# W_O split head by head into DRAM, and three token tiles of the output projection inside the last attention frame

## Chip, cores and metric

One core of one Trainium2 chip. The metric is the device time of one execution in microseconds. The kernel before takes 1924.18 us, the median of three runs (1923.65 to 1924.56).

## What is computed

One transformer layer, post-norm, 2048 tokens, width 512, 16 heads of 128, FFN width 2048:

```python
q, k, v = (einsum('bpd,hde->bphe', x, W) + b for W, b in ...)       # x: (1, 2048, 512)
scores = where(causal, einsum('bqhe,bkhe->bhqk', q, k) / sqrt(128), -100000)
z = einsum('bkhe,bhqk->bqhe', v, softmax(scores))
x = layernorm(x + einsum('bqhe,hed->bqd', z, W_O) + b_O)
w1q, w2q = ternary(w1), ternary(w2)    # sign(w) where |w| >= 0.7 * mean|w|, else 0
x = layernorm(x + gelu(x @ w1q.T + b1) @ w2q.T + b2)
```

## The kernel before

Every fp32 operand of a product is kept as two halves: hi, a rounded cast (float32r), and lo, what the cast left over. A product a*b is three matmuls into one PSUM bank (hi*hi, hi*lo, lo*hi). Engines run their instructions in order, each with its own program, and meet by semaphores.

**Attention** (`attention_stage`). The work of one head is a list of items with positions (`head_items`), 40 positions per head, for 40 tiles of scores (128 keys by up to 512 queries, in four groups of queries of 4, 8, 12 and 16 tiles). A head's items reach over two frames of 40 positions (`frame`): projections and scores first, exponentials and value products (`pv`) 25 positions later. Each engine walks through the same sorted list and emits what is its own. TensorE: projections (L792 to L794), scores (L823 to L825), value products (L858 to L860), transposes for the maximum and the sum. ScalarE: copies out of PSUM, exp, hi casts (L547, L614). VectorE: running maximum (L700), subtraction (L722), running sum (L736). GpSimd: the low half of the probabilities (L531) and the multiplication of z by the reciprocal sums (L538). SyncE: all loads; it also sends the reciprocals to DRAM and back as a broadcast (L429, L434) and stores each group's z (L439). Beside that, each frame loads one 128x512 block of w1 and one of w2T into one buffer `f_raw` and VectorE sums their absolute values.

There are 17 frames. In the last one (`last_frame`) no new head starts; scores 31 to 39 and the value products of head 15 are left. Into it are put the load of W_O in eight parts of two heads (L999), its casts on ScalarE (L1003) and low halves on VectorE (L1009), the load of z tile 0 (L991), its cast (L1014) and low half (L1018), and the 48 matmuls of token tile 0 of the output projection, one head per 1.3 positions (`fill`, L1163 to L1165).

**Output projection** (`projection_stage`). Sixteen token tiles of 128 tokens, two PSUM banks, written as pairs. For each tile i: SyncE loads z tile i+1 into the one buffer `zt_raw` once the low half of tile i is taken (`load_z`), then the tile's x block, then a block of 1024 columns of w1 or w2 into `f_raw` once the ternary step of the tile before has read it. ScalarE casts z (L1014) and takes a root. VectorE takes z's low half of tile i+1 (L1018), then, for tile i, waits for TensorE, adds the residual (r_t, L1130), bn_stats (L1132), the comparison `below` (L1135), the ternary weights (L1142), the mean and variance, five small operations of `post_norm` and the normalized tile x1_t (L1099), which GpSimd stores to DRAM. GpSimd adds bias to x (L1065).

**FFN** (`ffn_stage`). Four groups of 512 tokens. Its first load of x1 (L1264) is issued before projection tile 15, its transposes come before that tile on TensorE, and its first matmul (L1407) follows that tile.

Of the kernel before, what the change touches and what calls it, by code (L numbers as in the profile page):

```python
# [17 lines left out]
F32 = mybir.dt.float32  # L18
# [6 lines left out]
P = 128  # L25
# [87 lines left out]
def head_items():  # L113
# [149 lines left out]
def attention_stage(nc, sem, sbuf, banks, ident, H, T, DM, DH, xT, wq, wk, wv, bqkv, f1, f2, abs_sums, z_dram, rinv_dram):  # L263
# [6 lines left out]
    WO_PARTS = 8  # L270
# [12 lines left out]
    x_raw = sbuf.over("x_raw", [P, GROUPS, C, BANK], F32, "odd")  # L283
    f_raw = sb("odd", "f_raw", [P, DM])
# [6 lines left out]
    z_raw = sb("q", "z_raw", [P, 2, BANK])  # L291
    vt = sb("q", "vt", [P, BANK])
# [57 lines left out]
    f_summed = sem("f_summed")  # L350

# [11 lines left out]
    bank_ring = [n % SBANKS for n in pair_tiles]  # L363

# [29 lines left out]
    def for_heads(eng, run):  # L394
# [8 lines left out]
        run(Head(None, H), last_frame(H, WO_PARTS))  # L403
# [5 lines left out]
    def sync(sp, wo_load, zt_load):  # L409
# [13 lines left out]
        def run(frame_head, items):  # L423
            for d, it in items:
# [28 lines left out]
                elif kind == "f_load":  # L453
# [4 lines left out]
                    head.wait(sp, f_summed, 2, n)  # L458
# [13 lines left out]
    def gpsimd(pool):  # L472
# [68 lines left out]

        for_heads(pool, run)

    def scalar(act, wo_hi_part, zt_hi_part):
# [21 lines left out]
        def run(frame_head, items):  # L566
            for d, it in items:
                head, kind, n = frame_head.back(d), it[0], it[1] if len(it) > 1 else 0
                if kind == "unit":
# [58 lines left out]
                elif kind == "wo_split":  # L628
# [916 lines left out]
```

## Time and profile before

| what | us |
|---|---|
| median of three runs | 1924.18 |
| the profiled execution | 1924.27 |
| its span, first to last instruction | 1922.6 |
| TensorE busy | 1869.7 |
| VectorE busy | 1576.1 |
| ScalarE busy | 1207.7 |
| GpSimd busy | 983.9 |

The mean granted clock of TensorE is 0.987 of full speed. The busy times are sums over the whole span; all other times below count from the span's start. In the rows, PE is TensorE, PEld its weight loads, DVE is VectorE, ACT ScalarE, POOL GpSimd and SP SyncE; "SPq" is a DMA issue by SyncE.

### The profile page before, as it was taken

The page shows a single profiled execution, that of the slowest core. Times are in us where ns is not written, and L with a number is a line of the kernel's source. Part 1 is how long each engine was busy: PE and PEld are TensorE (multiplying, and loading weights), DVE is VectorE, ACT ScalarE, POOL GpSimd, SP SyncE. Part 2 cuts the span into 40 slices and gives each one's busy share as a digit, 9 for nine tenths or more (in the row PEclk, how much of TensorE's full clock was granted, in tenths as well). Part 3 has the DMA queues.
Part 4 walks back from the last instruction along what each step waited for, and adds up shares of the span by engine and source line. Part 5 has one row for each costly group of instructions (what it writes and reads, how often), then busy time and mean ns, then how long its engine had stood idle before and what let it go on. Part 6 is the DMA issues. An engine that isn't in the chain of part 4 may idle for free.

```text
span 1922.6 us, 33387 instructions
## 1 busy us (share of the span) xinstructions
PE 1869.7 (97%) x9138; PEld 1540.0 (80%) x9138; DVE 1576.1 (82%) x2833; ACT 1207.7 (63%) x2383; POOL 983.9 (51%) x907
## 2 busy tenths in 40 slices
PE   8999999999999999999999999999987699999998
PEld 7888888888888888888888888878875588888886
DVE  5989899999999898989989999889898566645554
ACT  4777777777777777777777777777776112222221
POOL 2556566666666666656556666666656222211110
PEclk9999999999999999999999999999998799999999
DMA  4101111111110111101111111111032555401100
GB/s 131 40 23 51 27 47 34 46 33 51 29 51 23 51 38 36 51 23 51 28 45 39 46 34 50 24 50 29 28 99 61 181 202 186 142 28 44 44 22 23
DMA packets 103047, 107.58 MB, mean 56 GB/s; under 512 B 16608, under 2 KB 73952, under 8 KB 100832
## 3 DMA queue, kind: packets, MB, share of 16 engines
q1 hardware_dynamic: 99872, 100.59, 17.7%
q0 software_dynamic: 1280, 4.20, 0.6%
q8 instruction: 78, 1.28, 0.3%
q10 hardware_dynamic: 1728, 0.79, 0.1%
q14 instruction: 89, 0.73, 0.1%
HBM read 80.25 MB, written 25.30 MB: 55 GB/s over the span
## 4 chain that ended last, share of the span: by engine, by line
PE 92%; DVE 4%; DMA 2%; issue 2%; ACT 1%; POOL 0%; SPq 0%; ACTq 0%; DVEq 0%; POOLq 0%
PE bank L792 9%; PE bank L794 9%; PE bank L793 9%; PE bank L858 7%; PE bank L824 6%; PE bank L825 6%; PE bank L823 6%; PE bank L860 6%; PE bank L859 6%; PE bank L1423 3%; PE bank L1424 3%; PE bank L1163 3%; PE bank L1164 3%; PE bank L1165 3%; PE bank L1407 3%; PE bank L1408 3%
## 5 line engine op out<-in xcount | busy, mean ns | idle before, releaser
L531 POOL TENSOR_TENSOR lo_odd<-p_odd,p_hi 128x512 fp32r<-128x512 f32 (+1 forms) x352 | 395.1, 1135 | 298.1 <-DVE bank L730 117.6
L531 POOL TENSOR_TENSOR lo_even<-p_even,p_hi 128x512 fp32r<-128x512 f32 (+3 forms) x288 | 326.9, 1146 | 228.4 <-ACT p_hi L547 91.4
L792 PE MATMUL bank<-x_hi,w_hi 128*128 128x512 f32 x768 | 320.5, 417 | 3.3 <-DVE x_lo L642 2.5
L700 DVE TENSOR_TENSOR top<-bank,top 128x512 f32<-128x512 f32 (+2 forms) x528 | 308.7, 585 | 10.6 <-ACT p_odd L547 5.0
L794 PE MATMUL bank<-x_hi,w_lo 128*128 128x512 f32 x768 | 302.4, 394 | 0.0
L793 PE MATMUL bank<-x_lo,w_hi 128*128 128x512 f32 x768 | 301.4, 392 | 0.0
L858 PE MATMUL bank<-p_hi,v_hi 128*128 128x512 f32 (+3 forms) x640 | 250.5, 391 | 5.4 <-ACT z_raw L547 2.4
L860 PE MATMUL bank<-p_hi,v_lo 128*128 128x512 f32 (+3 forms) x640 | 234.7, 367 | 0.0
L824 PE MATMUL bank<-q_lo,k_hi 128*128 128x512 f32 (+3 forms) x640 | 233.0, 364 | 0.0
L823 PE MATMUL bank<-q_hi,k_hi 128*128 128x512 f32 (+3 forms) x640 | 232.3, 363 | 0.6 <-DVE top L700 0.6
L825 PE MATMUL bank<-q_hi,k_lo 128*128 128x512 f32 (+3 forms) x640 | 232.8, 364 | 0.0
L722 DVE TENSOR_TENSOR p_odd<-p_odd,bank 128x512 f32<-128x512 f32 (+1 forms) x352 | 210.0, 597 | 24.6 <-PE bank L843 23.6
L614 ACT ACTIVATE p_odd<-p_odd 128x512 f32<-128x512 f32 (+1 forms) x352 | 198.6, 564 | 26.7 <-DVE p_odd L722 26.4
L547 ACT ACTIVATE p_hi<-p_odd 128x512 fp32r<-128x512 f32 (+1 forms) x352 | 199.2, 566 | 4.4 <-PE bank L860 2.7
L547 ACT ACTIVATE p_odd<-bank 128x512 f32<-128x512 f32 (+1 forms) x352 | 185.9, 528 | 24.0 <-PE bank L825 15.1
L722 DVE TENSOR_TENSOR p_even<-p_even,bank 128x512 f32<-128x512 f32 (+3 forms) x288 | 172.9, 600 | 17.8 <-PE bank L843 16.8
L614 ACT ACTIVATE p_even<-p_even 128x512 f32<-128x512 f32 (+3 forms) x288 | 163.6, 568 | 30.0 <-DVE p_even L722 29.7
L736 DVE TENSOR_TENSOR bank<-bank,p_odd 128x512 f32<-128x512 f32 (+1 forms) x280 | 165.1, 590 | 9.4 <-ACT p_odd L614 9.0
L794 PEld LDWEIGHTS bank<-x_hi,w_lo 128*128 128x128 f32 x768 | 144.5, 188 | 32.7
L547 ACT ACTIVATE p_even<-bank 128x512 f32<-128x512 f32 (+3 forms) x288 | 153.4, 533 | 25.6 <-PE bank L825 15.0
L547 ACT ACTIVATE p_hi<-p_even 128x512 fp32r<-128x512 f32 (+3 forms) x288 | 164.2, 570 | 2.7 <-PE bank L860 1.1
L792 PEld LDWEIGHTS bank<-x_hi,w_hi 128*128 128x128 f32 x768 | 146.0, 190 | 24.6 <-DVE x_lo L642 2.9
(125 smaller groups left out, 3999.9 us busy)
## 6 DMA issues: line engine op xcount, KB each, us to landing
rinv_all<-rinv_scratch SPq DMA_DIRECT2D x64, 256.0 KB, 4.0
z_scratch<-z_raw SPq DMA_DIRECT2D x64, 256.0 KB, 2.4
zt_raw<-z_scratch SPq DMA_DIRECT2D x16, 1024.0 KB, 4.8
f_raw<-in_w SPq DMA_DIRECT2D x16, 256.0 KB, 4.2
f_raw<-in_w2T SPq DMA_DIRECT2D x16, 256.0 KB, 2.6
wo_raw<-in_wo SPq DMA_DIRECT2D x8, 512.0 KB, 3.3
x_t<-in_x SPq DMA_DIRECT2D x16, 256.0 KB, 4.9
f_raw<-in_w1T SPq DMA_DIRECT2D x8, 512.0 KB, 3.1
```

The lines of the kernel that those rows point to most:

```text
L531: pool.tensor_tensor(slot(s, n, True)[:, 0:w], slot(s, n)[:, 0:w], p_hi[:, n % PRING, 0:w].bitcast(F32), ALU.subtract).then_inc(lo_done, 1)
L547: return nc.scalar.activation(out, src, ACT.Copy)
L614: nc.scalar.activation(s[:, 0:w], s[:, 0:w], ACT.Exp, scale=SCALE).then_inc(exp_done, 1)
L722: dve.tensor_tensor(s[:, 0:w], s[:, 0:w], shift[:, columns(n)], ALU.subtract).then_inc(sub_done, 1)
L792: nc.tensor.matmul(out[:], w_hi[:, col, c, :], x_hi[:, c, blk], start=(c == 0), stop=False)
L793: nc.tensor.matmul(out[:], w_hi[:, col, c, :], x_lo[:, c, blk], start=False, stop=False)
L794: last = nc.tensor.matmul(out[:], w_lo[:, col, c, :], x_hi[:, c, blk], start=False, stop=(c == C - 1))
L823: nc.tensor.matmul(out[:, 0:w], k_hi[:, keys], q_hi[:, g % 2, qs], start=True, stop=False)
L824: nc.tensor.matmul(out[:, 0:w], k_hi[:, keys], q_lo[:, g % 2, qs], start=False, stop=False)
L825: last = nc.tensor.matmul(out[:, 0:w], k_lo[:, keys], q_hi[:, g % 2, qs], start=False, stop=(kt < 4 * g))
L858: nc.tensor.matmul(z_ps[:, cols], v_hi[:, keys], hi, start=(kt == 0), stop=False)
L860: nc.tensor.matmul(z_ps[:, cols], v_lo[:, keys], hi, start=False, stop=end).then_inc(pv_done, 1)
```

## The change

**W_O.** In each normal frame but the first, SyncE loads one head's W_O (128x512, 256 KB) into `f_raw` at position 2.2; ScalarE casts it to `wo_high` at 6.0 (the buffer of `vt`), GpSimd subtracts in place to `wo_low` at 6.9, and SyncE stores both halves to a DRAM tensor `wo_dram` at 8.6. In the last frame ScalarE issues eight loads (`wo_get`) of the halves of two heads each, 1 MB, head 0 excepted, which is split on the spot. The eight two-head splits on ScalarE and VectorE of the last frame go.

**Three tiles in the frame.** Token tiles 0, 1 and 2 are projected in the last frame, head 1 first and head 0 last, from positions 4.1, 15.0 and 25.0, one head per 1.1 positions; the last z step of attention is at position 34.95. Their z is loaded at 1.7, 12.2 and 16.5 and split in quarters of four heads, cast by ScalarE, low halves by GpSimd (eight) or VectorE (four). The sums of |w| are put together at 21.3.

**Projection.** It starts with tile 3 on TensorE, with four PSUM banks in place of two, and is written out without loops. On VectorE the post-processing still covers tiles 0 to 15, and x1_t now lies over attention's z_raw, so VectorE first waits for the last z stores. On SyncE, the order of the loads of a tile is new. The first x1 load of the FFN is issued at i = 12. The FFN's PSUM banks and xt buffers are placed elsewhere.

The diff, cut to its core:

```diff
+    for n, (pos, kind) in enumerate(((2.2, "wo_load"), (6.0, "wo_hi"), (6.9, "wo_lo"), (8.6, "wo_store"))):
+        put(pos, kind)
...
-def last_frame(heads, parts):
-    extra = [(0.2, ("wo_load", 0)), (0.3, ("wo_load", 1)), (0.4, ("zt_load",))]
-    per = heads // parts
-    for n in range(parts):
-        extra.append((3.0 + 2.9 * n, ("wo_split", n)))
-        if n + 2 < parts:
-            extra.append((3.3 + 2.9 * n, ("wo_load", n + 2)))
-    extra.append((10.5, ("zt_split",)))
-    extra += [(12.5 + 1.3 * h, ("fill", h)) for h in range(heads)]
+TAIL_TILES = 3
+PIECES = 4
+WO_LOADS = 8
+PIECE_LO = (("pool", "pool", "pool", "pool"), ("dve", "pool", "dve", "pool"), ("dve", "pool", "dve", "pool"))
+TAIL = dict(wo0=1.8, zt=(1.7, 12.2, 16.5), hi=(3.4, 12.9, 22.0), hstep=1.25, lo=0.05, fill=(4.1, 15.0, 25.0), step=1.1,
+            thr=21.3)
...
+def last_frame(heads):
+    extra = [(0.05 + 0.01 * n, ("wo_get", n)) for n in range(WO_LOADS)]
+    extra += [(0.2, ("wo_raw0",)), (TAIL["wo0"], ("wo_first",)), (0.4, ("bo_load",))]
+    for i in range(TAIL_TILES):
+        extra.append((TAIL["zt"][i], ("zt_load", i)))
+        for n in range(PIECES):
+            extra += [(TAIL["hi"][i] + TAIL["hstep"] * n, ("zp_hi", i, n)),
+                      (TAIL["hi"][i] + TAIL["hstep"] * n + TAIL["lo"], ("zp_lo", i, n))]
+        extra += [(TAIL["fill"][i] + TAIL["step"] * n, ("fill", i, h)) for n, h in enumerate(fill_heads(heads))]
+    extra += [(TAIL["thr"], ("thr",)), (13.0, ("ft_load", 0)), (22.0, ("x_load", 0)), (22.5, ("x_load", 1))]
...
+                    if n == 0:
+                        head.wait(sp, wo_stored, 32, 0)
+                    else:
+                        head.wait(sp, f_summed, 2, n)
                     sp.dma_start(f_raw[:], f_v[n][head.index(), :, :]).then_inc(f_loaded, 16)
                 elif kind == "wo_load":
+                    if frame_head.reg is None and frame_head.add == 0:
+                        continue
+                    head.wait(sp, f_summed, 2, 0)
+                    sp.dma_start(f_raw[:], wo[head.index(), :, :]).then_inc(wo_in, 16)
+                elif kind == "wo_store":
+                    if frame_head.reg is None and frame_head.add == 0:
+                        continue
+                    head.wait(sp, wo_low_ready, 1, 0)
+                    h = head.index()
+                    sp.dma_start(wo_dram[h, 0, :, :], wo_high[:].bitcast(F32)).then_inc(wo_stored, 16)
+                    sp.dma_start(wo_dram[h, 1, :, :], wo_low[:].bitcast(F32)).then_inc(wo_stored, 16)
...
+                elif kind == "zt_load":
                     if n == 0:
-                        sp.wait_ge(unit_full, len(UNITS) * H)
-                    wo_load(sp, n)
-                elif kind == "zt_load":
-                    sp.wait_ge(z_stored[0], 16 * (2 * (H - 1) + 1))
-                    zt_load(sp)
+                        sp.wait_ge(z_stored[0], 16 * (2 * (H - 1) + 1))
+                    elif n == 1:
+                        sp.wait_ge(s_full, NT * H)
+                    else:
+                        ring_drained(sp, range(8))
+                    tail["zt_load"](sp, n)
+                elif kind == "ft_load":
+                    sp.wait_ge(s_full, NT * H)
+                    tail["ft_load"](sp, n)
+                elif kind == "x_load":
+                    ring_drained(sp, range(8, EVEN))
+                    tail["x_load"](sp, n)
...
+                elif kind == "wo_lo":
+                    if frame_head.reg is None and frame_head.add == 0:
+                        continue
+                    head.wait(pool, wo_high_ready, 1, 0)
+                    pool.tensor_tensor(wo_low[:], f_raw[:], wo_high[:].bitcast(F32), ALU.subtract
+                                       ).then_inc(wo_low_ready, 1)
...
+                elif kind == "zp_lo" and PIECE_LO[n][it[2]] == "pool":
+                    tail["piece_lo"](pool, n, it[2])
...
+                        if g == 0:
+                            head.wait(act, wo_stored, 32, 0)
...
+                elif kind == "wo_hi":
+                    if frame_head.reg is None and frame_head.add == 0:
+                        continue
+                    head.wait(act, vx_full, GROUPS, 0)
+                    head.wait(act, wo_in, 16, 0)
+                    hi_part(wo_high[:], f_raw[:]).then_inc(wo_high_ready, 1)
+                elif kind == "wo_get":
+                    if n == 0:
+                        act.wait_ge(unit_full, len(UNITS) * H)
+                        act.wait_ge(wo_stored, 32 * (H - 1))
+                    tail["wo_get"](act, n)
...
+                elif kind == "zp_hi":
+                    if n == 0 and it[2] == 0:
+                        act.wait_ge(unit_full, len(UNITS) * H)
+                    tail["piece_hi"](act, n, it[2])
...
+                elif kind == "zp_lo" and PIECE_LO[n][it[2]] == "dve":
+                    tail["piece_lo"](dve, n, it[2])
+                elif kind == "thr":
+                    dve.wait_ge(f_summed, 2 * H)
+                    tail["sum_parts"](dve)
...
+                elif kind == "thr":
+                    pe.wait_ge(top_ready, GROUPS * H)
+                    pe.wait_ge(qk_lo, len(QK) * H)
+                    pe.wait_ge(v_lo_ready, GROUPS * H)
+                    tail["sum_total"](pe)
                 elif kind == "fill":
-                    if n == 0:
+                    if n == 0 and it[2] == 1:
+                        pe.wait_ge(v_lo_ready, GROUPS * H)
+                        pe.wait_ge(top_ready, GROUPS * H - 1)
+                    elif n == 1 and it[2] == 1:
                         pe.wait_ge(copied, NT * H)
                         pe.wait_ge(max_done, len(MAXED) * H)
-                    fill(pe, n)
+                    tail["tail_product"](pe, n, it[2])
...
+    def wo_get(act, n):
+        hs = slice(max(1, n * 2), n * 2 + 2)
+        act.dma_start(wo_t[:, hs, :, :].bitcast(F32), wo_dram[hs, :, :, :].rearrange("h s e d -> e h s d")
+                      ).then_inc(wo_loaded[n], 16)
...
+    def zt_load(sp, i):
+        to = place(i)[0] if i < TAIL_TILES else zt_raw
+        if i == TAIL_TILES:
+            sp.wait_ge(out_full, 1)
+        elif i > TAIL_TILES:
+            sp.wait_ge(z_lo_ready, i - TAIL_TILES)
+        if i and i % GROUPS == 0:
+            sp.wait_ge(before["z_stored"][i // GROUPS % 2], 16 * (2 * (H - 1) + i // GROUPS // 2 + 1))
+        sp.dma_start(to[:], z_dram.rearrange("g i e h q -> (g i) e h q")[i, :, :, :]).then_inc(z_loaded, 16)
+    def x_load(sp, i):
+        if i >= 2:
+            sp.wait_ge(xb_ready, i - 1)
+        sp.dma_start(x_t[:, i % 2, :], x_v[i, :, :]).then_inc(x_loaded[i % 2], 16)
+    def ft_load(sp, i):
+        if i:
+            sp.wait_ge(ternary, i)
+        if i % 2 == 0:
+            sp.dma_start(f_raw[:], w1T[i // 2, :, :]).then_inc(f_loaded, 16)
+        else:
+            sp.dma_start(f_raw[:].rearrange("p (a d) -> p a d", d=DM), w2_v[i // 2, :, :, :]).then_inc(f_loaded, 16)
     def sync(sp, before_last):
...
-        load_z(sp, 1, 1)
-        sp.wait_ge(before["z_normed"], before["all_groups"])
-        sp.wait_ge(before["f_summed"], 2 * H)
-        def pair(it, least, before_last=None):
-            for p in range(2):
-                if p == 1 and before_last:
-                    before_last()
-                i = it * 2 + p
-                if isinstance(it, int) and i == 1:
-                    for s in before["z_stored"]:
-                        sp.wait_ge(s, before["stores"])
-                if not (isinstance(it, int) and i in (0, TILES - 1)):
-                    load_z(sp, i + 1, 2 * least + p + 1)
-                after(sp, xb_ready, i - 1, 2 * least + p - 1)
-                sp.dma_start(x_t[:, p, :], x_v[i, :, :]).then_inc(x_loaded[p], 16)
-                after(sp, ternary, i, 2 * least + p)
-                if p == 0:
-                    sp.dma_start(f_raw[:], w1T[it, :, :]).then_inc(f_loaded, 16)
-                else:
-                    sp.dma_start(f_raw[:].rearrange("p (a d) -> p a d", d=DM), w2_v[it, :, :, :]
-                                 ).then_inc(f_loaded, 16)
-        for_pairs(sp, pair, before_last)
+        zt_load(sp, TAIL_TILES)
+        for i in range(TILES):
+            if i + 1 < TILES:
+                ft_load(sp, i + 1)
+            if i + 2 < TILES:
+                x_load(sp, i + 2)
+            if TAIL_TILES < i + 2 < TILES:
+                zt_load(sp, i + 2)
+            if i == TILES - 4:
+                before_last()
...
+    def piece_hi(act, i, n):
+        hs = slice(n * HP, (n + 1) * HP)
+        raw, hi, _ = place(i)
+        act.wait_ge(z_loaded, i * 16 + 16)
+        nc.scalar.activation(hi[:, hs, :], raw[:, hs, :], ACT.Copy).then_inc(piece_hi_ready, 1)
+    def piece_lo(eng, i, n):
+        hs = slice(n * HP, (n + 1) * HP)
+        raw, hi, lo = place(i)
+        eng.wait_ge(piece_hi_ready, i * PIECES + n + 1)
+        eng.tensor_tensor(lo[:, hs, :], raw[:, hs, :], hi[:, hs, :].bitcast(F32), ALU.subtract
+                          ).then_inc(piece_lo_ready[PIECE_LO[i][n]], 1)
+    def zt_hi_part(act, i):
+        act.wait_ge(z_loaded, i * 16 + 16)
+        act.wait_ge(out_full, i - 1)
+        nc.scalar.activation(zt_hi[i % 2][:], zt_raw[:], ACT.Copy).then_inc(z_hi_ready, 1)
...
+        for i in range(TILES):
+            if i == TILES - 1:
+                before_last()
+            if TAIL_TILES <= i + 1 < TILES:
+                zt_hi_part(act, i + 1)
+            if i + 1 < TILES:
+                root_of(act, i)
...
+    def zt_lo_part(dve, i):
+        dve.wait_ge(z_hi_ready, i - TAIL_TILES + 1)
+        dve.tensor_tensor(zt_lo[i % 2][:], zt_raw[:], zt_hi[i % 2][:].bitcast(F32), ALU.subtract
+                          ).then_inc(z_lo_ready, 1)
...
+        for s in before["z_stored"]:
+            dve.wait_ge(s, before["stores"])
+        for i in range(TILES):
+            if i == TILES - 1:
+                before_last()
+            if TAIL_TILES <= i + 1 < TILES:
+                zt_lo_part(dve, i + 1)
+            dve.wait_ge(out_full, i + 1)
+            dve.wait_ge(xb_ready, i + 1)
+            if i:
+                dve.wait_ge(x1_ready, i)
+            dve.tensor_tensor(r_t[:], out_ps[i % 4][:], xb_t[:, i % 2, :], ALU.add).then_inc(r_ready, 1)
...
+    def tail_product(pe, i, h):
+        order = fill_heads(H)
+        if i == 0:
+            if h == 0:
+                pe.wait_ge(wo_first_lo_ready, 1)
+            elif h == 1 or h % 2 == 0:
+                pe.wait_ge(wo_loaded[h // 2], 16)
+        if h == 1 or h and h % HP == 0:
+            pe.wait_ge(piece_lo_ready[PIECE_LO[i][h // HP]], lo_rank(i, h // HP))
+        head_product(pe, i, h, h == order[0], h == order[-1])
...
+        for i in range(TAIL_TILES, TILES):
+            if i == TILES - 1:
+                before_last()
+            pe.wait_ge(z_lo_ready, i - TAIL_TILES + 1)
+            if i >= 4:
+                pe.wait_ge(r_ready, i - 3)
+            for h in range(H):
+                head_product(pe, i, h, h == 0, h == H - 1)
```

## Rows read from the trace of the kernel before

**Rows 1.** The page, part 1: busy time of each engine over the span.
```profile
PE 1869.7 (97%) x9138; PEld 1540.0 (80%) x9138; DVE 1576.1 (82%) x2833; ACT 1207.7 (63%) x2383; POOL 983.9 (51%) x907
```

**Rows 2.** Windows: us; then busy us per engine, granted clock (PEclk), DMA share, GB/s.
```profile
1380.00:1400.00 20.00, 20.00 (x95) 16.28 (x95) 17.65 (x32) 14.75 (x30) 10.39 (x10) 1.00 0.05 14
...
1412.50:1486.00 73.50, 59.13 (x243) 45.56 (x241) 67.93 (x104) 55.34 (x100) 50.15 (x39) 0.86 0.30 94
...
1420.00:1430.00 10.00, 7.18 (x36) 5.49 (x35) 9.92 (x17) 7.82 (x17) 4.98 (x5) 1.00 0.79 273
...
1490.00:1500.00 10.00, 0.00 (x0) 0.00 (x0) 0.00 (x0) 0.00 (x0) 1.51 (x1) 0.50 0.65 188
...
1520.00:1560.00 40.00, 40.00 (x178) 32.98 (x177) 28.78 (x50) 8.38 (x8) 11.56 (x8) 1.00 0.51 183
```

**Rows 3.** Timeline of one projection tile, with the r_t start of the tile before.
```profile
1518.41 0.69 DVE L1130 TENSOR_TENSOR r_t<-bank,xb_t 128x512 f32<-128x512 f32 x1 [2.77 <-PE bank L1165]
...
1529.22 0.34 SPq L991 DMA_DIRECT2D zt_raw<-z_scratch  x1
...
1529.29 0.69 DVE L1130 TENSOR_TENSOR r_t<-bank,xb_t 128x512 f32<-128x512 f32 x1 [2.60 <-PE bank L1165]
...
1532.89 0.39 SPq L1049 DMA_DIRECT2D f_raw<-in_w2T  x1
...
1534.01 1.92 ACT L1014 ACTIVATE zt_hi<-zt_raw 128x2048 fp32r<-128x2048 f32 x1 [0.63 <-DMA zt_raw<-z_scratch]
...
1534.48 0.55 DVE L1099 TENSOR_SCALAR x_t<-r_t,mv,small 128x512 f32<-128x512 f32 x1
```

**Rows 4.** Chain that ended last, from the last attention group to projection tile 1.
```profile
1485.18 1.40 DMA rinv_scratch<-rinv
1486.60 3.79 DMA rinv_all<-rinv_scratch
1490.52 1.52 POOL z_raw L538
1492.06 0.39 SPq L439
...
1493.05 7.88 DMA zt_raw<-z_scratch
1501.01 1.92 ACT zt_hi L1014
1502.95 2.30 DVE zt_lo L1018
1505.30 0.79 PE bank L1163
```

**Rows 5.** Chain and timeline at the end of the projection.
```profile
1652.60 0.33 SPq L1047 DMA_DIRECT2D f_raw<-in_w1T  x1
...
1653.03 6.97 DMA x<-x_scratch
...
1672.78 0.39 PE L1407 MATMUL bank<-xt_hi,w_t 128*128 128x512 f32 x1
```

**Rows 6.** Groups of instructions by line, last attention frame (1412.5 to 1492).
```profile
L531 POOL TENSOR_TENSOR lo_odd<-p_odd,p_hi 128x512 fp32r<-128x512 f32 (+3 forms) x24 | 29.4, 1252 | 11.5 <-DVE bank L730 8.5 <-ACT p_hi L547 1.7 <-DVE bank L736 1.2
...
L1009 DVE TENSOR_TENSOR wo_lo<-wo_raw,wo_hi 128x1024 fp32r<-128x1024 f32 x8 | 13.2, 1656 | 0.1
...
L1018 DVE TENSOR_TENSOR zt_lo<-zt_raw,zt_hi 128x2048 fp32r<-128x2048 f32 x1 | 3.3, 3274 | 0.0
```

**Rows 7.** Timeline: SyncE and ScalarE DMA issues (start us, us).
```profile
0.88 0.47 ACTq L551 DMA_DIRECT2D w_raw<-in_wq  x1
...
1422.51 0.34 SPq L991 DMA_DIRECT2D zt_raw<-z_scratch  x1
```

**Rows 8.** The page, part 6: issue, count, size, median us to landing.
```profile
z_scratch<-z_raw SPq DMA_DIRECT2D x64, 256.0 KB, 2.4
zt_raw<-z_scratch SPq DMA_DIRECT2D x16, 1024.0 KB, 4.8
```

More of the change, by code:

```diff
@@ L1054, in gpsimd @@
     def gpsimd(pool):
         pool.wait_ge(bo_loaded, 16)
-        def pair(it, least, before_last=None):
-            for p in range(2):
-                if p == 1 and before_last:
-                    before_last()
-                i = it * 2 + p
-                pool.wait_ge(x_loaded[p], it * 16 + 16)
-                after(pool, r_ready, i - 1, 2 * least + p - 1)
-                pool.tensor_tensor(xb_t[:, p, :], x_t[:, p, :], bo_all[:], ALU.add).then_inc(xb_ready, 1)
-                pool.wait_ge(x1_ready, i + 1)
-                pool.dma_start(x1_v[i, :, :], x1_t[:, p, :]).then_inc(x1_stored[p], 16)
@@ L1077, in scalar @@
     def scalar(act, before_last):
-        act.wait_ge(before["pv_done"], before["all_tiles"])
-        def pair(it, least, before_last=None):
-            for p in range(2):
-                if p == 1 and before_last:
-                    before_last()
-                i = it * 2 + p
-                if not (isinstance(it, int) and i == TILES - 1):
-                    after(act, out_full, i, 2 * least + p)
-                    zt_hi_part(act, i + 1, 1 - p)
-                if not (isinstance(it, int) and i == TILES - 1):
-                    root_of(act, i)
@@ L1096, in finish, with sum_parts @@
+    def sum_parts(dve):
+        dve.tensor_reduce(sums[:], abs_sums[:], AX_X, ALU.add).then_inc(sums_ready, 1)
+    def finish(dve, i):
         post_norm(nc, dve, var, r0, t1, t2, rstd, ln_chain, i * 5, root, root_ready, i + 1)
-        after(dve, x1_stored[p], it * 16, least)
-        dve.tensor_scalar(x1_t[:, p, :], r_t[:], mv[:, 0, 0:1], rstd, ALU.subtract, ALU.mult
+        if i >= 2:
+            dve.wait_ge(x1_stored[i % 2], i // 2 * 16)
+        dve.tensor_scalar(x1_t[:, i % 2, :], r_t[:], mv[:, 0, 0:1], rstd, ALU.subtract, ALU.mult
@@ L1151, in vector @@
-        for_pairs(dve, pair, before_last)
-    def tile_heads(pe, it, p, heads):
-        for h in heads:
-            if isinstance(it, int) and it == 0 and p == 0 and h % HP == 0:
-                pe.wait_ge(wo_lo_ready, h // HP + 1)
-            if isinstance(it, int) and it == 0 and p == 0 and h == 0:
-                pe.wait_ge(z_lo_ready, 1)
-            a_hi, a_lo = zt_hi[p][:, h, :], zt_lo[p][:, h, :]
-            nc.tensor.matmul(out_ps[p][:], a_hi, wo_hi[:, h, :], start=(h == 0), stop=False)
-            nc.tensor.matmul(out_ps[p][:], a_hi, wo_lo[:, h, :], start=False, stop=False)
-            last = nc.tensor.matmul(out_ps[p][:], a_lo, wo_hi[:, h, :], start=False, stop=(h == H - 1))
-            if h == H - 1:
-                last.then_inc(out_full, 1)
@@ L1169, in tensor @@
-    def tensor(pe, before_last):
-        def pair(it, least, before_last=None):
-            for p in range(2):
-                if p == 1 and before_last:
-                    before_last()
-                i = it * 2 + p
-                if isinstance(it, int) and i == 0:
-                    tile_heads(pe, it, p, range(FILL, H))
-                    pe.wait_ge(ones_ready, 1)
-                    pe.wait_ge(sums_ready, 1)
-                    nc.tensor.matmul(sum_ps, ones[:], sums[:], start=True, stop=True).then_inc(total_ready, 1)
-                else:
-                    pe.wait_ge(z_lo_ready, i + 1)
-                    after(pe, r_ready, i - 1, 2 * least + p - 1)
-                    tile_heads(pe, it, p, range(H))
-        for_pairs(pe, pair, before_last)
@@ new lines, in head_product @@
+    def head_product(pe, i, h, first, end):
+        a_hi, a_lo = place(i)[1][:, h, :], place(i)[2][:, h, :]
+        w_hi, w_lo = wo_t[:, h, 0, :], wo_t[:, h, 1, :]
+        nc.tensor.matmul(out_ps[i % 4][:], a_hi, w_hi, start=first, stop=False)
+        nc.tensor.matmul(out_ps[i % 4][:], a_hi, w_lo, start=False, stop=False)
+        last = nc.tensor.matmul(out_ps[i % 4][:], a_lo, w_hi, start=False, stop=end)
+        if end:
+            last.then_inc(out_full, 1)
+    def tail_product(pe, i, h):
+        order = fill_heads(H)
+        if i == 0:
+            if h == 0:
[5 more added lines that the diff above has]
+        head_product(pe, i, h, h == order[0], h == order[-1])
@@ L1487, in _ @@
             def _(sp):
-                attention["sync"](sp, projection["wo_load"], projection["zt_load"])
+                attention["sync"](sp, projection)
                 projection["sync"](sp, lambda: ffn["load_first"](sp))
@@ L1493, in _ @@
             def _(pool):
-                attention["gpsimd"](pool)
+                attention["gpsimd"](pool, projection)
                 projection["gpsimd"](pool)
@@ L1499, in _ @@
             def _(act):
[L1500 removed]
+                attention["scalar"](act, projection)
                 projection["scalar"](act, lambda: ffn["transposed_hi"](act, 0))
@@ L1511, in _ @@
             def _(pe):
-                attention["tensor"](pe, projection["first_heads"])
+                attention["tensor"](pe, projection)
                 projection["tensor"](pe, lambda: ffn["transpose_group"](pe, 0, 0))
```

243 lines of the change are left out of this document (112 added, 131 removed).

## Prediction

> **What bounds the kernel now.** I read the busy times first, then windows, then the chain that ended last, then the timeline of one tile. Over the span TensorE is busy 97% and ScalarE and GpSimd have room [rows 1]. The windows split that average. In a normal attention head TensorE is busy 20.00 of 20 us at clock 1.00, with ScalarE at 14.75 and GpSimd at 10.39 [rows 2]: TensorE is the bound, and room lies beside it. In the last attention frame (1412.5 to 1486.0) it is VectorE, busy 67.93 of 73.5 us, while TensorE is busy 59.13 at a mean clock of 0.86 [rows 2]. From 1490 to 1500 TensorE does nothing [rows 2]. In the projection it is full again, 40.00 of 40 us [rows 2]: 178 matmuls, so 0.225 us each, and 10.9 us for a token tile of 48, as two r_t starts confirm, 1518.41 and 1529.29 [rows 3].
>
> The chain explains the hole: reciprocal out, back as a broadcast, GpSimd's multiply, the z store, the load of z tile 1 (7.88 us), cast, low half, first matmul at 1505.30 [rows 4]. The FFN's first matmul starts at 1672.78, right behind the projection's last; I call this time E [rows 5]. FFN work after E does not change, so the forecast is how far E moves.
>
> **What the change takes away.** Projection tiles 1 and 2 leave the time after the frame: 15 tiles in 167.5 us become 13, worth 2 x 11.2 = 22.3 us. In the last frame eight low halves of W_O (13.2 us) and the one low half of z (3.3) leave VectorE [rows 6].
>
> **Normal frames.** Each of the heads after the first gets a W_O load, a ScalarE cast (a quarter of the 1.92 us cast of 2048 columns [rows 3], 0.5), a GpSimd subtract (1.25 [rows 6]) and two stores, with SyncE waiting for the subtract. Behind that wait on SyncE stand the weight loads of the next head, due 1.4 positions (some 3 us) later and needed far later. Cover: 5.2 and 9.6 free us in each 20 [rows 2]. I cost this at nothing. Were the cover gone, 15 x 1.75 = 26 us at most.
>
> **The last frame.** VectorE: 67.9 - 13.2 - 3.3 + four quarter pieces (0.8 each) = 54.7. GpSimd: 50.2 + nine pieces x 1.25 = 61.4. TensorE: 59.1 x 0.86 = 51 us at full clock, plus 32 more head products x 3 x 0.225 = 21.6, is 72.5. So TensorE becomes the bound, and the frame keeps its 73 us. But ten of those head products (6.8 us) come behind the last sum's transposes, which would so come some 6 us sooner. Against it: ScalarE issues eight W_O loads at the frame's start, before its casts; one such issue is 0.47 [rows 7], 3.8 in all, of which the buffers hide some; I take 2. And the first z load, issued at 1422.51 [rows 7], now runs beside 7.9 MB of W_O halves. The busiest window moves 273 GB/s at a DMA share of 0.79 [rows 2], so that stream lasts some 26 us, and a z load that gets half lands in about 8 us, not 4.8 [rows 8]; ScalarE stands waiting for it in order, and TensorE behind. I take 3. Net: the last z store leaves 1 us sooner; bounds 7 sooner and 5 later.
>
> By the Trainium skill (DMA: Bandwidth & Descriptors, section Issuing engines are not separate DMA queues) loads started by ScalarE and by SyncE run on the same 16 engines and interleave; were they separate, the result would be 3 us lower. No row shows a SyncE load beside so long a ScalarE stream.
>
> **From the frame to tile 3.** The z store is issued at 1492.06 [rows 4] and lands 2.4 later [rows 8], 1494.5; 1 sooner is 1493.5. VectorE waits for it, since x1_t lies over z_raw. It then does tiles 0 and 1 before it reaches the low half of z tile 3: ScalarE casts tile 3 behind the roots of 0 and 1, too. A tile's own work takes from 1529.29 to 1534.48 + 0.55 = 5.75 us [rows 3]. So 1493.5 + 11.5 + 2.3 [rows 4] + 0.3 of semaphores = 1507.6 for TensorE's start on tile 3. The hole gets no shorter.
>
> **The loop of the tiles, the deciding step.** Before, SyncE issues the load of the next z tile as soon as the low half is done and its other two loads stand behind it: 1529.22, together with r_t at 1529.29 [rows 3]. In the change the order is ft_load(i+1), x_load(i+2), zt_load(i+2), and ft_load(i+1) waits for the ternary of tile i. So the z load is queued behind a wait that ends only after r_t, bn_stats, below and ternary. VectorE in turn takes zt_lo(i+2) ahead of r_t(i+1). That closes a ring, with one z buffer and nothing in it parallel:
> r_t(i) to the f issue: 1532.89 - 1529.29 = 3.6 [rows 3];
> f issue to z landed: 7.4. Nearest is x1's 1 MB, issued 0.43 behind the same 0.5 MB f load and with an x load beside it: 1652.60 to 1653.03 + 6.97 = 1660.0 [rows 5];
> cast 1.92, low half 2.3 [rows 4].
> Sum 15.2 us for a tile of which TensorE needs 10.9. Bounds: the z load is third, 0.9 behind f; if it lands as fast as 4.8 [rows 8] the period is 13.5, with 7.9 [rows 4] it is 16.6. I take 15.2 because that row carries the same 1.8 MB.
>
> From zt_lo(3) to zt_lo(15) are 12 periods, 182.4 us. Tile 15 follows; after a pause TensorE starts slowly (tile 1 took 1505.30 to 1518.41, 13.1 us [rows 3, 4]), 13.1. x1's early load shares one period: 1.5. E = 1507.6 + 182.4 + 13.1 + 1.5 = 1704.6, 31.8 later than 1672.8. On the profiled execution's 1924.3 that gives **1956 us**; the median of the runs shown is 1924.2, the same for this purpose.
>
> **Rivals.**
> *The period stays TensorE's (faster).* For it: z loads land in 4.8 and the same VectorE work fits in 28.78 of 40 us [rows 2, 8]. E = 1507.6 + 12 x 10.9 + 14.6 = 1653, 20 sooner: 1904. It decides below a period of 12.5. Against: even the fastest load gives 13.5. Chance 0.09.
> *A wash.* The frame comes out 7 us early and the period is 13.5: E = 1501.6 + 162 + 14.6 = 1678, +5; somewhat better and it is within the noise. Chance 0.04.
> *The clock.* TensorE pauses 4 us in each tile. Its granted clock is at 0.50 over the idle 1490 to 1500, half speed, and tile 1 lost 2.2 us behind it [rows 2, 3, 4]. A loss up to 4.3 us is hidden in the period; all of a tile at half speed is 21.8, and midway, 18.5, gives +40: 1996. Chance 0.07.
> The Trainium skill (TensorE: Matmul & The Clock Gate, section HAM oscillation) describes just such a loop, waiting for DMA in each step and starting each one cold; by it each tile would cost 13.1, under 15.2, and the sum stands.
> *The normal frames pay.* The two operations and the wait per head are not hidden: +26 more, 1982. Full ScalarE windows would speak for it; there are none. Chance 0.05.
>
> **How the numbers follow.** Forecast 0.75: its own range is the period's, -20 and +17, with the frame's -6 and +6, so 1934 to 1978; that also serves as the range, leaving out most of the two faster cases and the two dearest. A measurement here tells 0.2%, 4 us. Slower 0.75 + 0.07 + 0.05 = 0.87; same 0.04; faster 0.09.
>
> **What would show it.** Right: in the projection, r_t starts about 15 us apart; TensorE busy some 11 of 15 with its idle put down to DVE zt_lo; VectorE's to ACT zt_hi and ScalarE's to the z DMA; z landing over 6 us; x_t and f issues just ahead of each z issue. TensorE full in normal frames, and tile 3 starting near 1507. Wrong: r_t starts 11 us apart, z issues ahead of the ternary, the last frame longer than 80 us, or normal frames over their present length.

## The result and the profile after

| | before | after |
|---|---|---|
| median of 4 runs | 1924.31 us (1923.65 to 1924.56) | 1989.64 us (1987.84 to 1989.80) |
| ratio to before | | 1.0338, interval 1.0326 to 1.035 |
| span of the profiled execution | | 1987.7 us, mean clock 0.979 |
| E, the FFN's first matmul | 1672.78 [rows 5] | 1737.97 |

The change costs 65.3 us, where 31.8 us were forecast. E moved by 65.2, so all of it lies ahead of the FFN. It does not lie in the normal frames. Windows of the kernel after (us; busy us per engine with counts; granted clock, DMA share, GB/s):

```profile
100.00:1400.00 1300.00, 1299.24 (x6550) 1073.27 (x6549) 1178.61 (x2143) 989.41 (x2042) 836.72 (x778) 1.00 0.18 47
...
1412.50:1486.00 73.50, 54.97 (x247) 43.22 (x245) 52.26 (x87) 47.37 (x94) 48.42 (x40) 0.86 0.58 193
...
1420.00:1430.00 10.00, 2.60 (x14) 1.83 (x12) 0.00 (x0) 0.00 (x0) 0.79 (x1) 0.78 1.02 344
...
1520.00:1560.00 40.00, 27.50 (x101) 21.74 (x102) 19.71 (x36) 6.08 (x6) 6.05 (x6) 0.84 0.39 131
```

Up to 1400 TensorE is full, as before [rows 2]. In the last frame no engine is full any more: TensorE 54.97 of 73.5 us, VectorE 52.26. And from 1420 to 1430 VectorE and ScalarE do nothing at all, while the DMA engines are full: 344 GB/s, where the same window had 273 before [rows 2]. In the projection TensorE is busy 27.5 of 40 us. So there are two losses, one in the frame and one in the loop.

**The first loss: ScalarE stands in its own DMA issues.** Its timeline:

```profile
1418.78 0.69 ACT L631 ACTIVATE vt<-bank,b_cur 128x512 f32<-128x512 f32 x1
1418.84 16.79 ACTq L1088 DMA_DIRECT2D wo_t<-wo_scratch  x8
1435.73 0.60 ACT L630 ACTIVATE p_odd<-bank 128x512 f32<-128x512 f32 x1 [16.26 <-issue]
```

The eight issues of the W_O loads take 16.79 us, not 3.8. Looked at singly, the first five took 3.22 us together and the sixth, seventh and eighth 5.31, 5.79 and 2.37:

```profile
1422.09 5.31 ACTq L1088 DMA_DIRECT2D wo_t<-wo_scratch  x1
...
1427.43 5.79 ACTq L1088 DMA_DIRECT2D wo_t<-wo_scratch  x1
...
1433.26 2.37 ACTq L1088 DMA_DIRECT2D wo_t<-wo_scratch  x1
```

The copy of a score tile out of PSUM into p_odd, which stands behind them in ScalarE's order, comes 16 us late, and the other compute engines wait for it. The waits of 1412.5 to 1500 (who waited, for whom: us in total, times, longest):

```profile
DVE top L802 <- ACT p_odd L630: 16.8, 2, 16.4
POOL lo_odd L603 <- ACT p_hi L630: 16.6, 2, 16.1
ACT p_odd L630 <- issue: 16.3, 1, 16.3
PEld bank L927 <- ACT p_odd L630: 15.0, 1, 15.0
PE bank L927 <- DVE top L802: 14.6, 1, 14.6
```

Behind ScalarE's own wait stands only "issue": it waited for nothing that the profile can name, and the row of its DMA issues fills the gap. The chain of work that ended last shows what is left of it at the frame's end:

```profile
1498.57 0.33 SPq L464
1498.89 2.92 issue
1501.81 2.98 DMA rinv_all<-rinv_scratch
1504.93 1.54 POOL z_raw L610
1506.49 2.57 DMA z_scratch<-z_raw
1509.35 0.70 DVE r_t L1240
```

The last z store goes out at 1506.49, where before it was 1492.06 [rows 4]: 14.4 later. TensorE starts on tile 3 another 17.7 later (the number in brackets is its idle time just before):

```profile
1524.23 0.80 PE L1264 MATMUL bank<-wo_t,zt_hi_k 128*128 128x512 f32 x1 [17.85 <-DVE zt_lo_k L1203]
```

**The second loss: the ring of the tiles.** One turn in the same chain:

```profile
1540.77 0.70 DVE r_t L1240
1541.49 0.69 DVE st L1242
1542.18 0.67 DVE below L1245
1542.94 1.30 DVE w_t L1252
1544.25 0.33 SPq L1124
1544.62 0.43 SPq L1117
1545.10 8.76 DMA zt_raw<-z_scratch
1553.88 1.92 ACT zt_hi_k L1184
1555.88 2.14 issue
1558.03 0.70 DVE r_t L1240
```

All of it is as forecast but one row. From r_t to the f issue (L1124) are 3.48 us (3.6 was taken), then the x load's issue (L1117), then the z load, cast, the low half (the row "issue" 2.14 is VectorE's low half at L1203, begun at 1555.82) and the next r_t. The row that differs is the z load: 8.76 us from its own issue. Over the loop, from issue to landing:

```profile
DMA to landing us min/median/max: 7.4/8.4/9.1
```

Before, the median was 4.8 [rows 8]. The loop's r_t starts are at 1524.10, 1540.77, 1558.03 and so on; from the first of them to TensorE's start on tile 15 at 1726.92 are twelve periods, 16.9 us each.

### The profile page after: what moved, and what is told of

Read it like the earlier page. It is cut to its first block, busy times and chain, and to the rows that moved or that the text cites. A ratio compares the mean times of both kernels' runs of the same rounds, so it can differ in the third digit from the quotient of the medians.

```text
span 1987.7 us, 33236 instructions
## 1 busy us (share of the span) xinstructions
PE 1884.2 (95%) x9138; PEld 1547.0 (78%) x9138; DVE 1557.4 (78%) x2825; ACT 1207.1 (61%) x2400; POOL 993.5 (50%) x931
## 4 chain that ended last, share of the span: by engine, by line
PE 82%; DMA 6%; DVE 5%; issue 3%; ACT 2%; ACTq 1%; SPq 1%; POOL 0%; DVEq 0%; POOLq 0%
PE bank L896 9%; PE bank L898 9%; PE bank L897 9%; PE bank L962 7%; PE bank L928 6%; PE bank L929 6%; PE bank L927 6%; PE bank L964 6%; PE bank L963 6%; DMA zt_raw<-z_scratch 5%; PE bank L1533 3%; PE bank L1534 3%; PE bank L1517 3%; PE bank L1518 3%; PE bank L969 1%
## 5 line engine op out<-in xcount | busy, mean ns | idle before, releaser
L927 PE MATMUL bank<-q_hi,k_hi 128*128 128x512 f32 (+3 forms) x640 | 233.2, 364 | 15.2 <-DVE top L802 15.2
L824 DVE TENSOR_TENSOR p_even<-p_even,bank 128x512 f32<-128x512 f32 (+3 forms) x288 | 173.3, 602 | 17.8 <-PE bank L947 16.8
```

What stands on the lines that cost most here:

```text
L824: dve.tensor_tensor(s[:, 0:w], s[:, 0:w], shift[:, columns(n)], ALU.subtract).then_inc(sub_done, 1)
L927: nc.tensor.matmul(out[:, 0:w], k_hi[:, keys], q_hi[:, g % 2, qs], start=True, stop=False)
```

## The experiments

Two questions: what each of the two losses costs, and whether the causes named are the causes. Ratios are to the kernel before, run on the same chip.

**E1: the z load ahead of the f load.** In SyncE's loop only:

```
 for i in range(TILES):
+    if TAIL_TILES < i + 2 < TILES:
+        zt_load(sp, i + 2)
     if i + 1 < TILES:
...
-    if TAIL_TILES < i + 2 < TILES:
-        zt_load(sp, i + 2)
```

> SyncE issues zt_load(i+2) ahead of ft_load(i+1) and x_load(i+2), and nothing else changes. Theory (the z load queued behind the wait for the ternary closes a ring of 16.9 us a tile): the period falls to TensorE's 10.9 to 11.2, 12 x 5.8 = 70 us less, 1989.6 to about 1920; tile 3 still starts near 1524 us. Rival (the z load is slow because x and f loads share the DMA engines, in whatever order): it still takes 8.3 us, and low half to low half is 8.3 + 1.9 + 2.3 = 12.5, so 53 us less, about 1937.

Measured: 1920.92 us, ratio 0.9984 (0.9974 to 0.9994); 68.7 us under the kernel after, as the theory had it (1920) and not the rival (1937). Its timeline:

```profile
1547.14 0.69 DVE L1240 TENSOR_TENSOR r_t<-bank,xb_t 128x512 f32<-128x512 f32 x1 [2.77 <-PE bank L1266]
...
1558.02 0.69 DVE L1240 TENSOR_TENSOR r_t<-bank,xb_t 128x512 f32<-128x512 f32 x1 [2.77 <-PE bank L1266]
```

r_t starts are 10.88 apart and VectorE waits for TensorE, no longer the reverse. The place of one load on SyncE, ahead of the wait for the ternary step and of two other loads, is worth all of the 65 us and a little more. The last z store still leaves late, at 1504.45, though the edit doesn't touch the frame; in the kernel after, E1, E3 and E7 (below), whose frames are the same, it leaves at 1506.49, 1504.45, 1505.68 and 1506.18, so one trace tells this store to about 2 us.

**E3: the z load first, but still behind the wait for the ternary.** It tells the wait from the place behind f and x.

```
 for i in range(TILES):
+    if TAIL_TILES < i + 2 < TILES:
+        sp.wait_ge(ternary, i + 1)
+        zt_load(sp, i + 2)
     if i + 1 < TILES:
```

> The z load still waits for the ternary of tile i, but goes out ahead of the f and x loads that wait for the same. It parts the ring's two surplus terms. Theory (being third behind 0.75 MB makes the load 8.3 us in place of 4.8): the landing falls to 4.8 to 5.5 us and the issue comes 1.0 us sooner, period 16.9 to 12.4 to 13.1, 46 to 54 us less, 1936 to 1944. Rival (the same 1.8 MB share the engines in any order): landing stays near 8, only the 1.0 us is saved, 12 us less, about 1977.

Measured: 1937.22 us, ratio 1.0068 (1.0048 to 1.0088), inside the theory's 1936 to 1944. The z load lands as fast as before, though the f and x loads are issued right behind it:

```profile
DMA to landing us min/median/max: 4.7/4.8/5.4
```

The r_t starts (1561.59, 1574.64, 1587.14) are 12.5 to 13 apart. So of the 6.0 us that a period of 16.9 has over TensorE's 10.9, about 4.2 are the place behind 0.75 MB of other loads, and 1.8 the wait. Had the three loads shared the DMA engines evenly in any order, E3 would have saved only the 12 us of the earlier issue; it saved 52. In the window 1560 to 1620, after, E3 and E1 in turn:

```profile
1560.00:1620.00 60.00, 47.43 (x181) 37.56 (x181) 24.31 (x49) 6.54 (x7) 7.36 (x8) 0.90 0.40 133
```

```profile
1560.00:1620.00 60.00, 52.50 (x226) 42.18 (x227) 34.95 (x65) 8.68 (x9) 16.53 (x10) 1.00 0.45 160
```

```profile
1560.00:1620.00 60.00, 60.00 (x267) 49.69 (x266) 40.77 (x76) 12.06 (x12) 11.10 (x11) 1.00 0.53 193
```

TensorE runs 181, 226 and 267 matmuls in the same 60 us. Its busy time alone hides part of that difference: after the change it is 21% short of 60, but the matmuls are 32% short of 267, since at the lower granted clock (0.90) each takes longer. So count the matmuls.

**E2: the W_O loads spread over the frame.**

```
-    extra = [(0.05 + 0.01 * n, ("wo_get", n)) for n in range(WO_LOADS)]
+WO_AT = (0.05, 0.06, 0.07, 2.0, 4.0, 6.0, 8.0, 10.0)
+    extra = [(pos, ("wo_get", n)) for n, pos in enumerate(WO_AT)]
```

> The eight W_O loads stay on ScalarE but are issued at positions 0.05, 0.06, 0.07, 2, 4, 6, 8 and 10 in place of eight in a row. Theory (ScalarE stood 16.8 us in issues because too many were outstanding, and the last z store slid 14.4 us with it): no issue over 1 us, the last z store near 1492 in place of 1506.5, the time 14 to 16 us less, about 1975. Rival (the 7.9 MB themselves are late, TensorE then waits for W_O or z tile 0): the pause moves to TensorE before a head product and the gain is under 5 us, 1985 or more.

Measured: 1984.48 us, ratio 1.0313 (1.0293 to 1.0334), 5.2 under the kernel after: a third of what the theory expected (14 to 16) and close to its rival (under 5). The gain is rough: there are two executions, 1982.36 and 1986.61, and the ratio's interval overlaps that of the change. The block is gone (three issues in 1.48 us, then single ones of 0.37 to 0.38), and the last z store leaves 7.2 sooner:

```profile
1499.33 0.39 SPq L475 DMA_DIRECT2D z_scratch<-z_raw  x1
```

But other waits are there:

```profile
POOL z_raw L611 <- DMA rinv_all<-rinv_scratch: 11.5, 3, 8.8
...
ACT z_raw L631 <- PE bank L965: 7.5, 3, 5.4
...
PE bank L970 <- DVE total L846: 6.6, 1, 6.6
ACT wo_t L1161 <- DMA f_raw<-in_wo: 6.1, 1, 6.1
```

The three loads at the start are still 2.5 MB, and what the frame then needs is small and due at once: head 0's W_O (ScalarE waits 6.1 us for it), the broadcast of the reciprocals (8.8 at worst) and the z store with the z load behind it, whose issues lie 8.3 us apart (1418.15 and 1426.41); with the burst it was 8.4, and before the change 2.6 (1419.88 to the 1422.51 of [rows 7]). So the first loss looks like two: the block, and the same stream in the way of small transfers. E5 tests the second.

**E4: E1 and E2 together.**

> Order of e1 and spacing of e2 together. If the two causes are all and add up: 1989.6 - 70 - 15 = 1905, and 1 per cent under the kernel before the change. If the shorter frame only lengthens the pause before tile 3, which hangs on the chain of the last z group and on VectorE's tiles 0 and 1: 1920.

Measured: 1913.98 us, ratio 0.9949 (0.9932 to 0.9965), between the two expectations. The last z store leaves at 1498.61, 5.8 sooner than in E1, and the time is 6.9 less: with the loop on TensorE's time, what the frame gives comes through in full.

**E5: E4 with the loads behind the first z tile.** Loads and the split of head 0 move later in the written order:

```
-WO_AT = (0.05, 0.06, 0.07, 2.0, 4.0, 6.0, 8.0, 10.0)
+WO_AT = (0.05, 2.9, 3.0, 5.0, 7.0, 9.0, 11.0, 13.0)
...
-TAIL = dict(wo0=1.8, ...
+TAIL = dict(wo0=12.0, ...
```

> As e4, with the W_O loads at positions 0.05, 2.9, 3.0, 5, 7, 9, 11, 13 and head 0's own split at 12.0 in place of 1.8, so that ScalarE waits for no load at the frame's start and z group 0's store and z tile 0's load have little traffic beside them. Theory (what e2 did not bring back, TensorE's 6.6 us before the sum's transposes and the z store's wait, comes from small transfers held up by W_O's 2.5 MB): those waits go, the last z store is issued 6 to 9 us sooner than in e4 (1498.6), and the time is 1905 to 1908. Rival (with three tiles TensorE's own work sets the frame, whatever the transfers): last z store within 2 us of 1498.6, time 1912 to 1914.

Measured: 1909.49 us, ratio 0.9926 (0.9906 to 0.9946). SyncE's issues:

```profile
1419.99 0.39 SPq L475 DMA_DIRECT2D z_scratch<-z_raw  x1
...
1423.92 0.33 SPq L1112 DMA_DIRECT2D zt_raw<-z_scratch  x1
...
1486.11 0.33 SPq L465 DMA_DIRECT2D rinv_scratch<-rinv  x1
...
1493.92 0.40 SPq L475 DMA_DIRECT2D z_scratch<-z_raw  x1
```

The z load follows the store by 3.9 us in place of 8.3, and the last z store is 4.7 sooner than in E4 (6 to 9 expected): right direction, short by a little. The edit moves two things at once, seven of the loads and head 0's own split, so what each of them gives is not known. The start of tile 3:

```profile
1511.60 0.80 PE L1265 MATMUL bank<-wo_t,zt_hi_k 128*128 128x512 f32 x1 [17.69 <-DVE zt_lo_k L1204]
```

The frame's window:

```profile
1412.50:1486.00 73.50, 66.22 (x304) 52.60 (x304) 59.32 (x101) 52.21 (x104) 58.53 (x48) 0.98 0.57 193
```

TensorE is busy 66.22 at clock 0.98, 64.9 us of work; nine head products start only after 1486 (6.1 of the forecast 72.5, so 66.4). TensorE is now the busiest engine of the frame, as I had forecast, though not a full one: it still stands idle for 7.3 us.

**E6: fifteen half loads in one burst.** What blocks ScalarE, the number of loads outstanding or their bytes? One head per load, in the kernel after:

```
-    extra = [(0.05 + 0.01 * n, ("wo_get", n)) for n in range(WO_LOADS)]
+    extra = [(0.05 + 0.01 * n, ("wo_get", n)) for n in range(1, 16)]
...
-    hs = slice(max(1, n * 2), n * 2 + 2)
+    hs = slice(n, n + 1)
```

> The kernel after the change, with W_O loaded by fifteen 512 KB transfers in a row on ScalarE in place of one of 512 KB and seven of 1 MB: the same bytes, twice as many issues. It asks what made the sixth issue wait. If it is the number of transfers outstanding, about the sixth of fifteen waits, after some 3 MB; if it is the data outstanding, the first nine (4.6 MB) go out at 0.4 us each and the tenth waits. By the count ScalarE stands shorter or longer, by the data the block ends at the same time, near 1435, and the time is within 3 us of 1989.6.

Measured: 1995.71 us in a single execution, 6 over the kernel after, where at most 3 were expected. The timeline:

```profile
1419.54 18.14 ACTq L1088 DMA_DIRECT2D wo_t<-wo_scratch  x15
1437.79 0.60 ACT L630 ACTIVATE p_odd<-bank 128x512 f32<-128x512 f32 x1 [17.61 <-issue]
```

Single issues took from 0.40 to 4.49 us, median 0.80. The sixth took 0.66, where the sixth of the eight had taken 5.31; only the eleventh took over 3 us. So the number of loads is not what blocks. The first long hold comes in both when some 5 MB have been issued (4.5 MB ahead of the sixth of eight, 5 MB ahead of the eleventh of fifteen), and the same 7.9 MB blocked for 18.1 in place of 16.8 us. But the first nine were not at 0.4 each, as the theory of bytes had it: they took 6.7 us together. The block goes with the amount of data rather than with the number of loads, as far as one trace of each shows; the rows that a load is made of grow with its bytes, so the two can't be told apart here. What exactly fills up stays open.

**E7: E1 with tile 3 cast first.** In E1, VectorE and ScalarE still finish tiles 0 and 1 before they split z tile 3. Here each split comes a tile sooner where the buffer allows:

```
+LO_BEFORE = {0: 3, 1: 4, 2: 5, 4: 6, 5: 7}
+LO_BEFORE.update({i: i + 1 for i in range(7, 15)})
...
-            if TAIL_TILES <= i + 1 < TILES:
-                zt_lo_part(dve, i + 1)
+            if i in LO_BEFORE:
+                zt_lo_part(dve, LO_BEFORE[i])
```

and the same for the cast on ScalarE and the load on SyncE.

> As e1, and ScalarE and VectorE split z tile 3 ahead of the post-processing of tile 0, tile 4 ahead of tile 1, tile 5 ahead of tile 2, and so on until VectorE has caught up (split before the tile: 3 before 0, 4 before 1, 5 before 2, 6 before 4, 7 before 5, then i+1 before i from 7 on). Theory (tile 3 starts late because VectorE does tiles 0 and 1 first): tile 3 starts when its load has landed and been split, near 1517 in place of 1522, and tile 4 follows with no pause, where e1 took 14.2 us from one to the next in place of 10.9: 5 + 3 = 8 us less than e1, 1912 to 1914. Rival (VectorE's 5.8 us per tile only moves, and the end comes when the post-processing of tiles 14 and 15 is done): no gain over e1's 1921.

Measured: 1914.90 us, ratio 0.9955 (0.9939 to 0.9971), 6.0 under E1, where 8 were expected. Tile 3 starts at 1516.15, where E1 has it at 1522.17, and the pause ahead of it is 10.13 us in place of E1's 17.73:

```profile
1516.15 0.80 PE L1266 MATMUL bank<-wo_t,zt_hi_k 128*128 128x512 f32 x1 [10.13 <-DVE zt_lo_k L1205]
```

**E8: E5 and E7 together.**

> e5 and e7 together. If the gains add: e5's time less 8 us, 1897 to 1900, 1.3 per cent under the kernel before the change; if the pause after the frame is set by the last z group alone: no more than 3 us under e5.

Measured: 1904.34 us, ratio 0.9894 (0.9877 to 0.991): 20 us (1.1%) under the kernel before and 85 under the change, the best of all. It is 5 under E5; 1897 to 1900 would have been the full sum. Tile 3 starts at 1506.10, 5.5 sooner than E5's 1511.60. The pause ahead of it is 7.7 shorter, but the last z store left 2.3 later than E5's 1493.92. The two frames have the same edits, and one trace tells this store to about 2 us.

```profile
1496.19 0.39 SPq L477 DMA_DIRECT2D z_scratch<-z_raw  x1
...
1506.10 0.80 PE L1267 MATMUL bank<-wo_t,zt_hi_k 128*128 128x512 f32 x1 [10.02 <-DVE zt_lo_k L1206]
```

**E9: E5 with only heads 14 and 15 split in the normal frames.** It asks whether those splits are really hidden.

```
 elif kind == "wo_hi":
-    if frame_head.reg is None and frame_head.add == 0:
+    if frame_head.reg is not None or frame_head.add not in (H - 2, H - 1):
         continue
```

and so for the load, the subtract and the stores.

> e5, with W_O split in heads 14 and 15 alone: 13 of the 15 loads, casts, subtracts and pairs of stores of the normal frames are left out, and the last frame loads these two heads' halves for all (the output projection so computes with the wrong weights, in the same number of steps). Theory (the normal frames hide the split): the time of e5, 1909.5, within 2 us. Rival (each of them costs what the two operations take): 13 x 1.75 = 23 us less, 1887.

Measured: 1908.23 us, ratio 0.9922 (0.9905 to 0.9938), the same as E5's 0.9926. The window of the normal frames has TensorE at 1298.68 of 1300 us, against 1299.24 in the kernel after: thirteen splits on ScalarE and GpSimd cost nothing that can be measured.

**E10: E5 with two tiles in the frame in place of three.**

```
-TAIL_TILES = 3
+TAIL_TILES = 2
```

> e5 with two token tiles in the last frame in place of three; tile 2 follows the frame. It asks what the third tile is worth. TensorE has 10.9 us less before the end of the frame, 4 us of it ahead of the last sum's transposes, so the last z store should come up to 4 us sooner, and one tile of 10.9 us is added behind: 5 to 9 us more than e5, 1915 to 1918. If TensorE is not what sets the frame, the store does not move and the whole 10.9 comes on top: 1920.

Measured: 1907.18 us, ratio 0.9909 (0.9893 to 0.9926), where 1915 to 1918 was expected: a miss. One tile more now stands behind the frame, 10.9 us. It is given back in two parts. The last z store is 3.9 sooner (expected), and the first tile behind the frame has to wait for the end work of one tile only, not two:

```profile
1490.06 0.40 SPq L475 DMA_DIRECT2D z_scratch<-z_raw  x1
```

```profile
1500.98 0.79 PE L1265 MATMUL bank<-wo_t,zt_hi_even 128*128 128x512 f32 x1 [16.94 <-DVE zt_lo_even L1204]
```

E5 starts its tile 3 at 1511.60, this kernel its tile 2 at 1500.98: 10.6 sooner, the price of the tile added. Without the change in VectorE's order that E8 makes, the third tile in the frame is worth nothing. What it is worth with that order was not run.

## Why the prediction was wrong in size and right in direction

What held:
- **Normal frames at nothing.** Windows and E9 agree.
- **The ring.** The wait of SyncE, the low half ahead of r_t and the one z buffer close it, and the chain shows its steps in that order. E1 opens it and the loop is TensorE's again at 10.9.
- **The hole gets no shorter.** TensorE's pause ahead of tile 3 is 17.85 us, where the pause before was 18.40. Two tiles of end work in it were foreseen; E7 takes some of it out.
- **The first z load beside the stream.** It landed in 8.3 us, where about 8 were forecast.
- **TensorE as the frame's busiest engine** (E5). In the change itself this did not come to bear, and E5 shows it at 66.22 of 73.5 us, not full.
- **The clock.** TensorE stands idle for about 4 us in each turn (3.81 and 4.46 ahead of the starts at 1540.91 and 1558.17). Behind such a pause the granted clock falls to 0.50, the 1.2 GHz level (1542 to 1544), and then goes back to 1.00, the 2.4 GHz level (from 1546). A tile's 48 matmuls so take 12.8 us in place of 10.9. That fits in the turn of 16.9 and costs nothing. The Trainium skill (TensorE: Matmul & The Clock Gate, section HAM oscillation — how this bites in real kernels) describes such a loop, cold at each step; the trace agrees, and in this case the DMA wait sets the period either way.

What failed, by E, forecast 1704.6, measured 1737.97:

| term | forecast | measured | off |
|---|---|---|---|
| TensorE's start on tile 3 | 1507.6 | 1524.2 | +16.6 |
| twelve periods | 182.4 (15.2) | 202.7 (16.9) | +20.3 |
| tile 15 | 13.1 | 11.05 | -2.05 |
| x1's early load | 1.5 | 0 | -1.5 |

Two terms failed: the issues of ScalarE, and the landing of a z load that stands third.

- **The issues of ScalarE**, costed at 2 us. I multiplied the price of one issue, 0.47 [rows 7], by eight. That row, at 0.88 us, is the first of four short issues at the kernel's start, of at most 256 KB each; these eight hold 7.9 MB. They took 16.8, and the last z store left at 1506.49 in place of 1491, 15.4 late and outside both bounds. Not all of that is the block: spreading the issues gives 7.2 back (E2), and moving them and head 0's split behind the first small transfers 4.7 more (E5 against E4), which is the stream beside those transfers. The 3 us that I took for the stream covered the first z load, and not the z store that the load has to wait for. The remaining 3.5 aren't taken apart. I had counted the stream's 26 us as time of the DMA engines, and its effect on others, but never asked whether the engine that issues it can leave. The Trainium skill (DMA: Bandwidth & Descriptors, section Issuing engines are not separate DMA queues) says that spreading DMA starts over engines saves only the issuing engine's time, usually small beside the DMA itself. The single issues of E2 (0.37 to 0.38 us) fit that; this burst does not: 16.8 us of ScalarE's time, and the measurement decides. By the same section of the Trainium skill, DMAs of different issuers interleave on the same engines; the trace of E2 agrees, where SyncE's z load follows its store by 8.3 us beside ScalarE's stream, and by 2.6 in the kernel before.
- **The z load in third place**, costed at 7.4 from the f issue, that is 6.4 from its own. It took 8.4, so 9.3 from f. The row of the x1 load that I took it from [rows 5] carries 0.5 MB ahead of it and 0.25 beside it; here all 0.75 MB go out first. E3 shows that the place is what counts: first of the three it lands in 4.8. Of my bounds, 7.9 from its own issue, the upper one, was the nearer, and even that fell short of the median: the period of 16.9 lies just outside the 13.5 to 16.6 that I gave it.

The remaining 1.2 us of the start on tile 3 lie between the last z store and TensorE's start: 17.7, where the forecast's terms give 16.5. The cast of tile 3 starts only at 1519.96, behind the root of tile 1, and its 1.9 us were not in the sum. The two terms behind the loop came out lower. Tile 15 was costed with a slow start, but the 16 transposes of the FFN stand ahead of it on TensorE and shorten its pause, and the granted clock stays at 1.00:

```profile
1720.00:1740.00 20.00, 18.39 (x89) 15.24 (x88) 11.31 (x20) 4.07 (x6) 0.56 (x1) 1.00 0.23 85
```

The turn with x1's early load, issued at 1699.37, took 16.2 us (r_t at 1694.43 and 1710.60), no longer than the others.

The two weigh about the same in this sum, but their mending isn't worth the same in time. With the block undone alone (E2), 5 us come back. With the z load moved alone (E1), 69: that takes out not only the 1.7 us that I had missed in each period but all of the 6.0 that a turn of the ring has over TensorE's time, twelve times. With the loop mended, E2's edit brings 6.9 (E1 to E4).

**A third, not in the sum:** I credited the change with 22.3 us for two tiles taken out of the time behind the frame. They were gone from there, but each puts its end work on VectorE ahead of the next tile's low half, and the tile's matmuls ahead of the last sum. E10 shows that the last of them brings nothing. This was inside my forecast's arithmetic (11.5 us for tiles 0 and 1), so it made no error there; it is where part of the change's gain goes even with both losses mended: E5 ends 14.7 us under the kernel before, not 22.3.

## What to carry to other kernels

Price a burst of DMA issues by its bytes as well as by its number, and don't put one ahead of work that others wait for: 7.9 MB in a row held ScalarE for 16.8 us, and spread over the frame, behind the small transfers that are due first, the same loads cost little. In a loop with one buffer, write down who waits for whom around a full turn, and issue the load that closes the ring first and without a wait that it doesn't need; here moving one load ahead of a wait and of two others was worth 69 us. When tiles of work are moved into an earlier stage, look at what their end work then stands in front of.

## What the runs showed of the hardware

- An issue on ScalarE's queue takes some 0.4 us when spread, and up to 5.8 us in a burst of 1 MB loads; with loads of half the size and twice the number, the burst blocks for about as long (16.8 and 18.1 us). The first hold of over 3 us comes at the sixth load of the eight and at the eleventh of the fifteen, with 4.5 and 5 MB issued ahead of it; what fills up wasn't settled.
- Three loads issued by one engine within 0.9 us don't share evenly: the 1 MB load lands in 4.8 us when it goes first, with 0.75 MB right behind it, and in 8.4 when it goes last.
- Small transfers suffer beside a long stream of another queue: a z load, which waits for its store to land, follows the store's issue by 2.6 us before, 3.9 in E5, 8.3 in E2 and 8.4 after the change.
- In the loop after the change, where TensorE pauses some 4 us ahead of each tile, its granted clock is 0.50 for a stretch near the tile's start, and the tile's 48 matmuls take 12.8 us; in E1's loop, without the pause, it is 1.00 and they take 10.9.
